# RWKV attention stage in a two-stage kernel: r projected with split parts, k and v read from PSUM by VectorE, two sums by accumulating DMAs, stage reordered

## The diff under test

r gets high and low parts as k and v have (`SPLIT` 3), with a low-part subtraction on VectorE and a leading-part copy on ScalarE, and its own buffer. ScalarE's copies of k and v are gone: VectorE's running maximum, its difference, and two products read `proj[0]` and `proj[1]` in PSUM, and TensorE waits for those readers before it writes there again. The additions of the denominator's and the numerator's state are issued by GpSimd as accumulating DMAs from SBUF to SBUF. The order of a step is changed on all three engines: `out_project` runs as one block of four tiles, transposes are made for the step after the next, and `residual` comes later in VectorE's step, after the next unit's running maximum.

```diff
-SPLIT = 2
+SPLIT = 3
-        mix_lo = sb("mix_lo", [P, SPLIT, CT, ST], F32R)
-        whole = sb("whole", [P, 2, CT, ST])
-        mix = [whole[:, 0], whole[:, 1], whole[:, 1]]
+        whole_at = nc.sbuf_base
+        whole = sb("whole", [P, SPLIT, CT, ST])
+        mix_lo = nc.alloc_sbuf_tensor_at("mix_lo", [P, SPLIT, CT, ST], F32R, offset=whole_at)
+        mix = [whole[:, 0], whole[:, 1], whole[:, 2]]
 GpSimd:
+            def add_states(u, p, q, old):
+                st = state[:, p]
+                if old:
+                    pool.wait_ge(den_added, u * 16)
+                pool.wait_ge(n2_ready, u + 1)
+                pool.wait_ge(den_state, u * 2 + 2)
+                pool.dma_start(gw[:, q], st[:, 2, :, 0:ST], accum_op=ALU.add).then_inc(den_added, 16)
+                if old:
+                    pool.wait_ge(num_added, u * 16)
+                pool.wait_ge(num_state, u * 2 + 2)
+                pool.dma_start(num[:, q], st[:, 1, :, 0:ST], accum_op=ALU.add).then_inc(num_added, 16)
+            for u in range(B * 4):
+                add_states(u, u % 2, u % 2, u > 0)
 ScalarE, in a step:
-                    evacuate_kv(u + 1, 1, 0, True)
-                    evacuate_kv(u + 1, 1, 1, behind)
-                        evacuate_kv(u + 2, 0, 0, True)
-                        evacuate_kv(u + 2, 0, 1, True)
+                        mix_leading(s + 1, 2)
 TensorE:
-                        pe.wait_ge((k_ready, v_ready, r_taken)[m], u)
+                        pe.wait_ge((kp_ready, n2_ready, r_taken)[m], u)
+                        if m == MV:
+                            pe.wait_ge(e2v_ready, u)
 TensorE, a step after the change:
+                    project(s, h, 1, u + 1, range(0, 3), True)
+                        project(s + 1, 1 - h, 0, u + 2, range(0, 1), True)
+                        out_project(s - 1, b - 1 + h, 1 - h, range(TT_), ahead)
+                        project(s + 1, 1 - h, 0, u + 2, range(1, 2), True)
+                        transposes(s + 2, h, range(0, 2), not (first and h == 0))
+                        project(s + 1, 1 - h, 0, u + 2, range(2, 3), True)
+                        transposes(s + 2, h, range(2, 4), True)
 VectorE:
-                                                 kb[:, i], st[:, 0, i, 0:1], ALU.add, ALU.max
+                                                 proj[0][:, i], st[:, 0, i, 0:1], ALU.add, ALU.max
-                nc.vector.tensor_tensor(kp[:], kb[:], st[:, 0, :, 0:ST], ALU.subtract).then_inc(kp_ready, 1)
+                nc.vector.tensor_tensor(kp[:], proj[0][:], st[:, 0, :, 0:ST], ALU.subtract).then_inc(kp_ready, 1)
-                nc.vector.tensor_tensor(ha[:], ha[:], vb[:, q], ALU.mult).then_inc(e2v_ready, 1)
+                nc.vector.tensor_tensor(ha[:], ha[:], proj[1][:], ALU.mult).then_inc(e2v_ready, 1)
+                dve.wait_ge(gw_ready, u + 1)
+                nc.vector.tensor_tensor(num[:, q], gw[:, q], proj[1][:], ALU.mult).then_inc(n2_ready, 1)
-                nc.vector.tensor_tensor(gw[:], gw[:], state[:, p, 2, :, 0:ST], ALU.add).then_inc(den_ready, 1)
-                nc.vector.tensor_tensor(vb[:, q], vb[:, q], state[:, p, 1, :, 0:ST], ALU.add).then_inc(num_ready, 1)
 VectorE, a step after the change:
+                    denominator_states(u, 0)
+                    weighted_values(u, 0)
+                    numerator_states(u, 0)
+                        add_shifted(s + 1, 0, range(CT))
+                        stats(s + 2, h, b * 16 + 32, range(0, 2), True)
+                    full_denominator(u, 0)
+                    state_start(u + 1, 1, h)
+                    running_max(u + 1, 1)
+                        mix_rest(s + 1, 0, (0, 2))
+                    output(u, 0, 0, h, s, not first)
+                        stats(s + 2, h, b * 16 + 32, range(2, TT_), True)
+                    denominator_states(u + 1, 1)
+                        aggregate()
+                    weighted_values(u + 1, 1)
+                        neg_mean_rstd(s + 2, True)
+                    numerator_states(u + 1, 1)
+                        add_shifted(s + 1, 1, range(CT))
+                    full_denominator(u + 1, 1)
+                        state_start(u + 2, 0, 1 - h)
+                        running_max(u + 2, 0)
+                        mix_rest(s + 1, 1, (0, 2))
+                        residual(s - 1, range(0, 2))
+                        add_shifted(s + 1, 2, range(CT))
+                    output(u + 1, 1, 1, h, s, not first)
+                        residual(s - 1, range(2, 4))
+                        mix_rest(s + 1, 2, (0, 2))
+                    if h == 0 and not first:
+                        gate_projection(b)
```

More of the change, by code:

```diff
@@ L74, in attention @@
         mix_hi = sb("mix_hi", [P, SPLIT, CT, ST], F32R)
-        mix_lo = sb("mix_lo", [P, SPLIT, CT, ST], F32R)
-        whole = sb("whole", [P, 2, CT, ST])
-        mix = [whole[:, 0], whole[:, 1], whole[:, 1]]
+        whole_at = nc.sbuf_base
+        whole = sb("whole", [P, SPLIT, CT, ST])
+        mix_lo = nc.alloc_sbuf_tensor_at("mix_lo", [P, SPLIT, CT, ST], F32R, offset=whole_at)
+        mix = [whole[:, 0], whole[:, 1], whole[:, 2]]
         state = sb("state", [P, 2, 3, 2, ST + 1])
[L79 to L83, removed]
+        kp_er = sb("kp_er", [P, 2, 2, ST])
+        kp, er = kp_er[:, 0], kp_er[:, 1]
+        num = sb("num", [P, 2, 2, ST])
+        gw = sb("out_weight", [P, 2, 2, ST])
         wo_ga = sb("wo_ga", [P, CT, C])
@@ L86, in attention @@
         e1, ha = state_bufs[:, 0], state_bufs[:, 1]
-        gw = sb("out_weight", [P, 2, ST])
         yT = sb("yT", [P, 2, CT, ST])
@@ L94, in attention @@
         chan_rows = state_bufs[0:5 * CT, 0, 0, 0:P]
-        w_raw = [t[:].rearrange("p a b c -> p (a b) c") for t in (k_bufs, vb, r_bufs)] + [wo_ga[:]]
-        wmod1 = whole[:].rearrange("p m c t -> p (m c t)").rearrange("p (k n) -> p k n", k=CT)
+        w_raw = [t[:].rearrange("p a b c -> p (a b) c") for t in (gw, num, kp_er)] + [wo_ga[:]]
+        wmod1 = whole[:, 0:2].rearrange("p m c t -> p (m c t)").rearrange("p (k n) -> p k n", k=CT)
         wmod_ga = yT[:, 1]
@@ L166, in attention @@
         in_psum = [sem("k_in_psum"), sem("v_in_psum"), sem("r_in_psum")]
-        k_ready = sem("k_ready")
-        v_ready = sem("v_ready")
         r_taken = sem("r_taken")
@@ L183, in attention @@
         n2_ready = sem("n2_ready")
-        den_ready = sem("den_ready")
+        den_added = sem("den_added")
         full_den_ready = sem("full_den_ready")
@@ L187, in attention @@
         inv_ready = sem("inv_ready")
-        num_ready = sem("num_ready")
+        num_added = sem("num_added")
         y_ready = sem("y_ready")
@@ L332, in mixprods @@
             def mixprods(s, m, cs, old):
[L334 to L342, removed]
+                if old:
+                    act.wait_ge(in_psum[m], s * 2)
                 for c in cs:
@@ L347, in mixprods, with mix_leading @@
                                          scale=per["chan"][:, m, c:c + 1]).then_inc(mixprod_ready, 1)
-            def mix_leading(s, m, old):
-                if old:
-                    act.wait_ge(in_psum[m], s * 2)
+            def mix_leading(s, m):
                 for k in range(0, CT, 2):
@@ L356, in mix_leading @@
                     nc.scalar.activation(mix_hi[:, m, k:k + 2], mix[m][:, k:k + 2], ACT.Copy).then_inc(mixhi_ready, 1)
[L358 to L367, removed]
             def evacuate_r(u, old):
@@ L393, in state_weights, with output_weight, log_den, inverse @@
                 nc.scalar.activation(ha[:], ha[:], ACT.Exp, scale=-1.0).then_inc(ha_ready, 1)
-            def output_weight(u, p, old):
+            def output_weight(u, p, q, old):
                 if old:
-                    act.wait_ge(y_ready, u)
+                    act.wait_ge(y_ready, u - 1)
                 for i in range(2):
                     c = 2 * p + i
-                    nc.scalar.activation(gw[:, i], kp[:, i], ACT.Relu, bias=per["cap_less_u"][:, c:c + 1], scale=-1.0
-                                         ).then_inc(gw_arg, 1)
+                    nc.scalar.activation(gw[:, q, i], kp[:, i], ACT.Relu, bias=per["cap_less_u"][:, c:c + 1],
+                                         scale=-1.0).then_inc(gw_arg, 1)
                 act.wait_ge(gw_arg, u * 2 + 2)
-                nc.scalar.activation(gw[:], gw[:], ACT.Exp, bias=per["log_cap"][:, 0:1], scale=-1.0
+                nc.scalar.activation(gw[:, q], gw[:, q], ACT.Exp, bias=per["log_cap"][:, 0:1], scale=-1.0
                                      ).then_inc(gw_ready, 1)
-            def log_den(u):
+            def log_den(u, q):
                 act.wait_ge(full_den_ready, u + 1)
-                nc.scalar.activation(gw[:], gw[:], ACT.Ln, scale=LOG_SCALE).then_inc(log_ready, 1)
-            def inverse(u):
+                nc.scalar.activation(gw[:, q], gw[:, q], ACT.Ln, scale=LOG_SCALE).then_inc(log_ready, 1)
+            def inverse(u, q):
                 act.wait_ge(log_ready, u + 1)
```

(142 more changed lines are left out.)

## The program it belongs to

```python
h = layernorm(x) * (1 + ca) + sa                 # x: (8, 1024, 512), f32
x = x + ga * attn(h)
h = layernorm(x) * (1 + cb) + sb
x = x + gb * ffn(h)

def attn(x):                                     # as (64, 256, 512) in the source's
    xx = shift_by_one_token(x)                   # shapes; here 8 sequences of 1024
    xk = x * mix_k + xx * (1 - mix_k)            # likewise xv, xr
    k, v, r = xk @ Wk.T, xv @ Wv.T, sigmoid(xr @ Wr.T)
    # recurrence over tokens, by channel, with a running maximum pp:
    #   y  = (e1 * aa + e2 * v) / (e1 * bb + e2)
    #   aa, bb = e1' * aa + e2' * v, e1' * bb + e2'
    return (r * y) @ Wo.T
```

## Baseline

| what | value |
|---|---|
| time, median of 3 runs | 1646.46 us (1646.08 to 1648.04) |
| profiled execution: its time, its span | 1645.78 us, 1644.0 us |
| PE busy over the span | 1580.9 us (96%) |
| DVE busy over the span | 1076.0 us (65%) |
| ACT busy over the span | 917.8 us (56%) |
| POOL busy over the span | 8.3 us (1%) |
| stretch 400 to 700 us: PE, DVE, ACT busy | 297.94, 288.01, 248.38 us |
| granted TensorE clock in that stretch | 1.00 of full speed |

### Its profile

How to read it: one execution, slowest core, us unless ns; L and a number is a source line. 1 busy time by engine, 2 the same in 40 slices (tenths; PEclk the granted TensorE clock), 3 DMA queues, 4 the chain that set the end, 5 groups by cost and what they waited for, 6 DMA issues and landing times. The chain is left out here.

```text
span 1644.0 us, 17248 instructions
## 1 busy us (share of the span) xinstructions
PE 1580.9 (96%) x6085; PEld 1113.7 (68%) x6085; DVE 1076.0 (65%) x1409; ACT 917.8 (56%) x1251; POOL 8.3 (1%) x14
## 2 busy tenths in 40 slices
PE   5989999999999999999999599999999999999997
PEld 3655666566665666565663488888888888888886
DVE  4899999999999999999894643232323332333336
ACT  4787887878878888888862562232323232222221
POOL 0000000000000000000000000000000000000000
PEclk9999999999999999999999799999999999999999
DMA  7001221112211122111311401010000000000212
GB/s 282 26 8 52 84 77 56 53 51 83 77 33 58 69 83 77 32 51 51 109 52 71 159 26 52 1 50 2 26 26 26 27 26 26 26 26 3 87 51 102
DMA packets 48277, 93.62 MB, mean 57 GB/s; under 512 B 3892, under 2 KB 3912, under 8 KB 48224
## 3 DMA queue, kind: packets, MB, share of 16 engines
q1 hardware_dynamic: 48224, 92.88, 16.3%
HBM read 71.87 MB, written 21.00 MB: 56 GB/s over the span
## 5 line engine op out<-in xcount | busy, mean ns | idle before, releaser
L1083 ACT ACTIVATE h_raw<-up 128x512 f32<-128x512 f32 x128 | 76.5, 597 | 470.0 <-PE up L1175 469.3
L1244 DVE TENSOR_TENSOR h_lo<-h_raw,h_hi 128x512 fp32r<-128x512 f32 x128 | 88.4, 692 | 242.3 <-ACT h_hi L1088 242.3
L528 PE MATMUL proj<-whole,wT 128*128 128x512 f32 x512 | 225.0, 593 | 2.0 <-DVE whole L707 2.0
L1254 DVE TENSOR_TENSOR y<-down,y 128x512 f32<-128x512 f32 x128 | 88.3, 691 | 211.7 <-PE down L1193 211.7
L546 PE MATMUL misc<-wo_ga,yT 128*128 128x512 f32 x512 | 225.1, 593 | 1.4 <-DVE wo_ga L794 1.4
L523 PE MATMUL proj<-mix_hi,wT_hi 128*128 128x512 f32 x512 | 215.5, 421 | 6.8 <-DVE mix_lo L714 6.8
L1173 PE MATMUL up<-xT_hi,w_hi 128*128 128x512 f32 x512 | 201.0, 393 | 5.1 <-issue 3.8
L524 PE MATMUL proj<-mix_lo,wT_hi 128*128 128x512 f32 x512 | 203.1, 397 | 0.0
L525 PE MATMUL proj<-mix_hi,wT_lo 128*128 128x512 f32 x512 | 203.1, 397 | 0.0
L1191 PE MATMUL down<-w_hi,h_hi 128*128 128x512 f32 x512 | 199.5, 390 | 0.9 <-ACT h_raw L1115 0.9
L1175 PE MATMUL up<-xT_hi,w_lo 128*128 128x512 f32 x512 | 200.1, 391 | 0.0
(11 more groups left out here) (123 smaller groups left out, 2207.9 us busy)
## 6 DMA issues: line engine op xcount, KB each, us to landing
xin<-in_x SPq DMA_DIRECT2D x16, 1024.0 KB, 5.4
xres<-in_x SPq DMA_DIRECT2D x16, 1024.0 KB, 7.4
ffn_wraw<-in_w SPq DMA_DIRECT2D x16, 1024.0 KB, 5.4
out<-xres SPq DMA_DIRECT2D x15, 1024.0 KB, 4.7
x<-out SPq DMA_DIRECT2D x4, 1024.0 KB, 7.3
out<-y SPq DMA_DIRECT2D x16, 256.0 KB, 2.0
y<-out SPq DMA_DIRECT2D x3, 1024.0 KB, 12.0
whole<-in_wmod SPq DMA_DIRECT2D x1, 2048.0 KB, 14.5
```

Source lines behind the costliest of these rows:

```text
L528: last = nc.tensor.matmul(proj[m][:, i], per["wT"][:, m - SPLIT, c, d * P:(d + 1) * P], mix[m][:, c], start=(c == 0), stop=(c == CT - 1))
```

## Forecast, written ahead of the run

A loop between VectorE (27.9 us) and TensorE (25.5) was taken to bound the step: 53.4, plus 1.5 allowed, about 55 against 52.1. That is 2.9 us over some 14 steps, 41 us more: 1686 us, range 1652 to 1732.

## Timing with the edit

New time over old: 1.0866, so slower.

| what | before | after |
|---|---|---|
| time, median | 1646.64 us | 1789.53 us (1788.29 to 1790.71) |
| profiled execution: its time, its span | 1645.78, 1644.0 us | 1788.29, 1786.5 us |
| PE, DVE, ACT busy in 400 to 700 us | 297.94, 288.01, 248.38 us | 255.47, 231.02, 201.30 us |
| granted TensorE clock in that stretch | 1.00 | 0.91 |

After over before is 1.0866 (95% interval 1.0847 to 1.0885): slower by 143 us. Before, TensorE filled the stretch with 297.94 of its 300 us; now no engine comes near to filling it. None sets the pace by its own work: they wait for each other.

A forecast was written before the change was run, and what follows sets the result against it.

The forecast's parts named there:

- a loop through k of the second unit: VectorE's work from k in PSUM to the first residual tile, then TensorE's work to the next k: 53.4 us a step.
- The failed step: VectorE's share of the loop, from k in PSUM through two running maxima to one residual tile: 27.9 us.
- TensorE's two tiles behind the stall: First work of TensorE's 25.5 us share of the loop, after the wait for the residual: 6.5 us.
- some 14 steps: Number of steps by which the 2.9 us added to each step were multiplied, giving 41 us.
- The allowance for the DMA: Estimated 1.5 us a step on the loop for semaphores, ScalarE's exponentials and an accumulating DMA; no row prices it.
- The gains: Two split r blocks save TensorE about 1.8 us a step; VectorE's swapped additions and subtractions save it about 2.4 us.
- 50.3 us a step and 1620 us: Strongest opposing case: VectorE's PSUM reads and waits shorter, loop does not close, TensorE sets the step; faster had chance 0.17.

## Afterwards

### Why the prediction was wrong

The direction was right and the size far too small: 1686 us was forecast, with 1652 to 1732 as the range, and 1789.53 was measured.

**The main cause: VectorE takes the first output tile too late.** The prediction said that TensorE's third output tile waits for a residual which VectorE now reaches only after two running maxima, and that this closes a loop through k of the second unit. That is what happens. TensorE stalls for 8.2 us in every step on just that wait, the step is 61.2 us instead of 52.1, and moving the first two residual tiles ahead of one running maximum and the low parts behind it, with nothing else changed, brought the kernel from 1789.53 to 1695.53 us, 94 of the 143 us lost.

**The failed step: what lies between k and VectorE's running maximum.** The loop was summed as if VectorE began the running maximum as soon as k was in PSUM, which gave 27.9 us for its part, 25.5 us for TensorE's and 53.4 in all. The work from the running maximum on was priced well: 27.0 us in the trace. But `add_shifted`, two `stats`, the first full denominator and small copies stand ahead of it in VectorE's order and start only 0.9 us after k is there, so that the maximum begins 6.1 us late. They start so late because ScalarE's product for the next step's mix overwrites bytes that the k projection still reads as low parts. The diff lays `mix_lo` over `whole`, and for that the changed kernel's `mixprods` waits for `in_psum[m]`, until k is there; the prediction gave this no term. Giving the whole mix of k its own bytes, with the order of each engine's work left alone, took 49 us off (1740.67 us, step 58.0, 3.2 us less). In that kernel the running maximum still begins about 3 us after k is there: half of the 6.1 us is the wait, and the rest is the order.

**A term left out: the clock after a stall.** TensorE's two tiles behind the stall were counted at 6.5 us; they took 9.3, with a granted clock of 0.70 there and 1.00 before the stall. The Trainium skill, page "TensorE: Matmul & The Clock Gate", section "Part 1: The HAM clock gate (the "warmup" mystery)", says that the clock has two levels, 1.2 and 2.4 GHz, the lower one for an idle engine. The trace agrees: the longest matmul record of `out_project` has 1222 ns against a median of 592, about the double:

```profile
L531 PE MATMUL misc<-wo_ga,yT x160: 591/592/1222, 399.8 to 670.0; 128*128 128x512 f32 x160
```

With the two residual tiles taken earlier the stall shrank to 2.0 to 2.2 us. Behind it the block of tiles took 7.1 us in five of thirteen steps and 8.4 to 8.8 us in eight, so this term became smaller and did not vanish.

The loop then closes to the measured step: 53.4 us forecast, plus 6.1 ahead of the running maximum, plus 2.8 for the clock, less 0.9 by which VectorE's part was overpriced, is 61.4; measured 61.2. Of the 0.9, 0.3 us is in the prediction's own sum: it set two running maxima at 7.6 us, where its prices give 7.3. It also multiplied by some 14 steps, where the 143 us lost are 15.7 times 9.1.

**The allowance for the DMA was not needed.** The prediction added 1.5 us a step, from no row, for semaphores, ScalarE and the accumulating DMA. VectorE waited 0.28 us a step for that DMA, and leaving the DMAs and their additions out of the changed kernel gave only 5 us (1784.4 us).

**The gains were there, and hidden.** The r projection of a unit takes 5.7 us in the changed kernel (553.99 to 559.67 us), against 6.9 as one float32 block before. VectorE's scans read k from PSUM at 1267 ns where they took 1272 from SBUF. The prediction held that without the loop TensorE would set 50.3 us a step and 1620 us. With the two residual tiles taken earlier, the whole mix of k in its own bytes and the additions left out, the kernel took 1621.71 us with a step of 50.5. That kernel does less than the one designed, so it bears out TensorE's share of the sum and not 1620 us for the change. With the first two of these but the DMAs in place it took 1664.03 us: the gain then goes to the DMAs, whose denominators VectorE awaits for 27.2 us in that kernel. So the change with these two mends, and with v computed from r's low weight parts to make room, was still 1% slower than before.

What stays open: how the 42 us between these two kernels split between the waits for the denominator and all else that their removal moves, and whether the additions cost less on VectorE. Neither was run.

### What to carry to other kernels

When an in-order engine's list is rearranged, take each wait of the other engines on it and add up what stands in that list ahead of the release, from the point where the list itself waits for them; that sum, gone once around, is a lower bound of the step, whatever the engines' busy times say. In the same walk read buffers that now share bytes as waits: here one line of memory layout was worth 49 us. A transfer that is free while another wait covers it is priced again when that wait is gone: the same 64 DMAs were worth 5 us and then 42.

### What the runs showed of the hardware

A stall has an echo. In the step read closely TensorE stood still for 8.1 us, with a mean granted clock of 0.73 in it, and then ran the next two tiles at 0.70, 9.3 us in place of 6.5. With the residual tiles taken earlier it stood still for 2.0 to 2.2 us in thirteen steps. In eight of them the tiles behind it were slow: in one, the clock was 1.00 in the stall and fell after TensorE had gone on, 0.78 over the 7.9 us of the tiles. In five they were not: in one, the clock was 1.00 in the stall and over the 6.2 us of the tiles. No run shows what decides between the two.

An accumulating DMA of 512 KB from SBUF to SBUF lands in 5.0 to 5.1 us (medians of 32), and takes 1.2 us of GpSimd to issue. The two groups in the list of DMA issues of the changed kernel:

```profile
out_weight<-state POOLq DMA_DIRECT2D x32, 512.0 KB, 5.0
num<-state POOLq DMA_DIRECT2D x32, 512.0 KB, 5.1
```

In the kernel with the residual tiles taken earlier and the whole mix of k in its own bytes, issued just behind two loads of 1 MB, it took 10.8 us, with the DMA engines at 0.81 to 0.89 of their time in the stretches from 549 to 560 us. The Trainium skill, page "DMA: Bandwidth & Descriptors", section "SWDGE vs HWDGE vs iDMA", says that an engine serves its hardware and software queues by turns; the doubled landing time agrees with such sharing, though no run here shows the turns.
